# An attention stage whose row maxima enter the query operand in four VectorE steps instead of six

## The chip, the cores and the metric

One core of a Trainium2 chip runs the whole program. The metric is the device time of one execution in microseconds (us), as the median of several. Five engines work side by side and meet only at semaphores: TensorE (PE in the profile, with PEld for its weight loads), VectorE (DVE), ScalarE (ACT), GpSimd (POOL) and SyncE (SP), which issues the transfers here.

## What is computed

The block takes x of shape 8 x 512 x 128. It applies a modulated layer norm and a gated delta-rule attention, then a second modulated norm and a transformer block with softmax attention and a mixture of experts. The part that matters here is the softmax attention of that second block, cut to its core:

```python
h = rmsnorm(X, norm1_w)                       # B, S = 8, 512; D_MODEL = 128
q = (h @ wq).reshape(B, S, 16, 8)             # 16 heads of width 8
k = (h @ wk).reshape(B, S, 16, 8)
v = (h @ wv).reshape(B, S, 16, 8)
scores = jnp.einsum('bshd,bthd->bhst', q, k) / sqrt(8)
attn = jax.nn.softmax(scores, axis=-1)        # subtract the row's maximum, exp, divide by the sum
ctx = jnp.einsum('bhst,bthd->bshd', attn, v)
```

## The kernel before

A loop of four passes takes the batch two sequences at a time. A pass runs `delta_net`, then `attention`, `attention_output` and `experts`, each closed by a barrier of all engines. Only `attention` is changed.

**Operands in slots.** The products of queries and keys need almost float32 precision, and TensorE is given bfloat16. So each float32 number is split into three bfloat16 parts (high, middle, last), and for every token and head there is a slot of 64 bfloat16 numbers, eight groups of eight. The tiles are `q_slots` (`t.qs`) and `k_slots` (`t.kx`). `Q_EIGHTS` and `K_EIGHTS` say which groups hold which part. One product over 64 rows then adds up the needed products of parts. Two groups are zeroed at the start (L1642). In one of them, three places from `MAX_AT` = 40 hold 1 on the keys' side (L1645). The queries' side gets the three parts of minus the row maximum there, so that a second product of the same operands gives score minus maximum.

**The start of a pass.** TensorE makes queries, keys and values of both sequences (L1526). ScalarE copies them out (L1566) and writes the high parts (L1568). `parts` makes the rest in four steps: number minus high part into `qk_rest` (L1412), that cast into the middle groups (L1413), the rest minus the middle part again into `qk_rest` (L1414), and that cast into the last group (L1415). VectorE does this for the queries of the first sequence. GpSimd does it for the keys of the first, then the queries and the keys of the second. `turned` (L1465) then transposes slots on TensorE, eight blocks a call, and ScalarE (L1578) and VectorE (L1649) copy them out as `q_T` and `k_T`.

**Groups of four heads.** The order is written out by hand, for two sequences times four groups, so eight groups a pass and 32 in all. For a group, `maxima` (L1481) computes all scores a first time, in eight calls of two matmuls, and `largest` on VectorE (L1624) reduces each call's 128 x 1024 numbers to row maxima. `into_queries` (L1632 to L1637) then writes the maxima into `q_slots`. `again` on TensorE (L1492) waits for that, and transposes the group's slots anew. `copied_again` on ScalarE (L1583) replaces the group's part of `q_T`. Then come `score` (L1505, 16 a group, into a ring of three PSUM banks), Exp on ScalarE (L1608), and `values` (L1519), which multiplies by the values and a column of ones.

The groups overlap. While one is scored, TensorE also issues the maxima of the next, spread between its scores. Around the change of groups TensorE's order is: score 15, a `maxima` call, `again` of the next group, `values` of the last four scores, then the next group's first three scores. On VectorE, the eight reductions of a group are followed by `into_queries`, and then by the next group's reductions, whose first two lie ready.

Of the kernel before, what the change touches and what calls it, by code (L numbers as in the profile page):

```python
# [1363 lines left out]
def attention(nc, t):  # L1364
# [24 lines left out]
    LAST = len(GROUPS) * TQ - 1  # L1389
    ring = []  # L1390
    for M in range(LAST + 1):
        ring += [("again", M // TQ)] * (M % TQ == 0) + [("score", 4 * M + e) for e in range(4)]
    place = {job: k for k, job in enumerate(ring)}
# [26 lines left out]
    def score_bank(kind, n):  # L1420
        return sc[place[kind, n] % RING]
# [11 lines left out]
    with nc.Block() as block:  # L1433
# [10 lines left out]
        def _(pe):  # L1444
# [23 lines left out]
            def maxima(u):  # L1468
                if u >= len(GROUPS) * EACH:
                    return  # L1470
                s, g = GROUPS[u // EACH]
                q, h2 = u % EACH // 2, 2 * g + u % 2
# [5 lines left out]
                if u == len(GROUPS) // 2 * EACH:  # L1478
                    pe.wait_ge(tr_ok, 3 * TQ)
                for r in range(2):  # L1480
                    m = pe.matmul(mb[u % 2][:, r, :], t.qT[rows2[r], s, h2, q * 128:(q + 1) * 128], t.kT[rows2[r], s, h2, :],  # L1481
                                  start=True, stop=True)
                m.then_inc(max_ps, 1)

            def again(i):
                s, g = GROUPS[i]
                pe.wait_ge(neg_ok, i + 1)
                emptied(pe, "again", i)
                for q in range(TQ):
                    for b in range(2):  # L1490
                        at = 8 * q + 2 * g + b
                        m = pe.transpose(as_blocks(score_bank("again", i))[:, 2 * q + b, :], blocks(s, 0)[:, at * 128:(at + 1) * 128], t.identb[:, :])  # L1492
                m.then_inc(again_ps, 1)

            def score(n):
                M, e = divmod(n, 4)
                if M > LAST:
                    return
                i, keys = divmod(M, TQ)
                s, g = GROUPS[i]  # L1500
                h2, r = 2 * g + e // 2, e % 2
# [3 lines left out]
                pe.matmul(score_bank("score", n)[:, :], t.kT[rows2[r], s, h2, keys * 128:(keys + 1) * 128], t.qT[rows2[r], s, h2, :],  # L1505
                          start=True, stop=True).then_inc(sc_ps, 1)

            def values(M):
                i, keys = divmod(M, TQ)
                s, g = GROUPS[i]  # L1510
                pe.wait_ge(exp_ok, 4 * (M + 1))
                if not keys:
                    if M:
                        pe.wait_ge(cx_ok, M // TQ)
# [3 lines left out]
                for j in range(4):  # L1518
                    last = pe.matmul(cx[32 * j:32 * j + 32, :], t.va[:, s, keys, 4 * g + j, :], pt[:, M % PR, j, :],  # L1519
                                     start=keys == 0, stop=keys == TQ - 1)  # L1520
                last.then_inc(cx_ps, 1)
# [10 lines left out]
            pe.wait_ge(k0_ok, TQ)  # L1532
            for u in range(EACH):
                maxima(u)
                turned(2 * TQ + u)
            maxima(EACH)
            maxima(EACH + 1)
            again(0)
            for n in range(RING):
                score(n)  # L1540
            for M in range(LAST + 1):
                i, m = divmod(M, TQ)
                u = EACH * (i + 1) + 2 + 2 * m
                if not m:
                    maxima(u)
                score(4 * M + 3)
                if m < TQ - 1:
                    score(4 * M + 4)
                    maxima(u + 1)
                    score(4 * M + 5)  # L1550
                    maxima(u + 2)
                    score(4 * M + 6)
                    values(M)
                else:
                    maxima(u + 1)
                    if i + 1 < len(GROUPS):
                        again(i + 1)
                    values(M)
                    for e in range(RING):
                        score(4 * M + 4 + e)  # L1560

        @block.scalar
        def _(a):
# [16 lines left out]
            def copied_again(i):  # L1580
                s, g = GROUPS[i]
                a.wait_ge(again_ps, i + 1)
                a.activation(t.qT[:, s, 2 * g:2 * g + 2, :].rearrange("p b (q t) -> p q b t", q=TQ),  # L1583
                             as_blocks(score_bank("again", i)).rearrange("p (q b) t -> p q b t", q=TQ), ACT.Copy).then_inc(again_ok, 1)

            def context(G):
                s, g = divmod(G, 4)
                a.wait_ge(cx_ps, TQ * (G + 1))
                a.activation(t.cx[:, g, :, s, :], cx[:, :].rearrange("p (c t) -> p c t", c=TILES), ACT.Copy).then_inc(cx_ok, 1)

# [10 lines left out]
            copied_again(0)  # L1601
            for M in range(LAST + 1):
                if M >= PR:
                    a.wait_ge(cx_ps, M - PR + 1)
                for e in range(4):
                    n = 4 * M + e
                    a.wait_ge(sc_ps, n + 1)
                    a.activation(pt[:, M % PR, e, :], score_bank("score", n)[:, :], ACT.Exp).then_inc(exp_ok, 1)  # L1608
                    if e == 1 and M and M % TQ == 0:
                        context(M // TQ - 1)  # L1610
                if M % TQ == TQ - 1 and M < LAST:
                    copied_again(M // TQ + 1)
            context(LAST // TQ)

        @block.vector
        def _(v):
# [3 lines left out]
            def largest(u):  # L1620
                s, g = GROUPS[u // EACH]
                q, h = u % EACH // 2, 4 * g + 2 * (u % 2)
                v.wait_ge(max_ps, u + 1)
                v.tensor_reduce(mx[:, s, q, h:h + 2], mb[u % 2][:, :, :], AX, ALU.max).then_inc(max_ok, 1)  # L1624

            def into_queries(i):
                s, g = GROUPS[i]
                hs = slice(4 * g, 4 * g + 4)
                q = t.qs[:, s, :, :].rearrange("p (q h) z -> p q h z", q=TQ)[:, :, hs, :]
                m = mx[:, s, :, hs]  # L1630
# [19 lines left out]
            for i in range(len(GROUPS)):  # L1650
                for u in range(EACH * i, EACH * (i + 1)):
                    largest(u)
                into_queries(i)
# [413 lines left out]
```

## Time and profile before

| | us |
|---|---|
| median of three runs | 3049.96 (3049.11 to 3058.96) |
| profiled execution, its own time | 3054.62 |
| its span in the trace | 3053.0 |
| mean granted TensorE clock over the span | 0.864 of full speed |
| four attention stages, first matmul to the next stage's first | 129.24, 126.51, 128.96, 129.25 |
| `TENSOR_REDUCE` L1624 on VectorE | 303.8 busy, 256 instructions |
| Exp L1608 on ScalarE | 268.4 busy, 512 instructions |
| `DVE q_slots L1637` waited for by TensorE at L1492 | 13.6, at 32 places |

The span is cut by attention stages that begin at 535.70, 1289.20, 2041.00 and 2795.28 us. An engine's busy share over the whole span says little, since the stages have different limits; what counts is which wait ends last in the attention stage.

### The profile page before, as it was taken

Reading aid. Unit: us, or ns where it says so; the run is one execution under the profiler, and the core shown is the slowest. Engines: PE = TensorE matmul, PEld = TensorE weight load, DVE = VectorE, ACT = ScalarE, POOL = GpSimd, SP = SyncE. Lnnn points to the kernel's source line nnn. Section 1 sums busy time; section 2 is a strip of 40 time slices with the busy share of each in tenths; the row PEclk is TensorE's granted clock in tenths of the full one; section 3 lists DMA queues with packets and bytes.
Section 4 is the critical chain, followed back from the end, with each engine's and each line's share of the span. In section 5 each row is a group of like instructions: output and inputs, shape, how many; then the busy total and the mean of one; then the engine's idle time right before and its main releaser. Section 6 shows DMA issues by size and latency. Waiting matters only on the chain. (4 is left out here: it accounts for less than half of the span.)

```text
span 3053.0 us, 75788 instructions
## 1 busy us (share of the span) xinstructions
PE 2377.0 (78%) x31979; PEld 1557.6 (51%) x32011; DVE 1836.9 (60%) x3872; ACT 1439.9 (47%) x2495; POOL 1047.2 (34%) x1381
## 2 busy tenths in 40 slices
PE   3788886879678888687957888768795788876888
PEld 1466665336346656523635666652363556665245
DVE  3666555766457564585555666458555557636845
ACT  3455542762444553285245455338424545533742
POOL 2554553200145554410034555440003556444000
PEclk7799887899779888899977898779997779887999
DMA  2000000010000000001000000000100000000010
GB/s 58 2 2 2 2 2 1 1 54 1 9 2 2 2 2 3 1 1 54 1 8 2 2 2 2 3 1 1 54 1 9 2 2 2 3 2 1 1 54 8
DMA packets 35724, 27.83 MB, mean 9 GB/s; under 512 B 5022, under 2 KB 34726, under 8 KB 35366
## 3 DMA queue, kind: packets, MB, share of 16 engines
q1 hardware_dynamic: 35366, 22.75, 2.7%
q8 instruction: 262, 4.29, 0.6%
q14 instruction: 96, 0.79, 0.1%
HBM read 20.65 MB, written 2.10 MB: 7 GB/s over the span
## 5 line engine op out<-in xcount | busy, mean ns | idle before, releaser
L1054 DVE SCALAR_TENSOR_TENSOR conv_acc<-conv_ps,taps,conv_acc 128x506 f32<-128x506 f32 (+2 forms) x576 | 427.9, 744 | 129.9 <-ACT conv_acc L846 118.9
L1624 DVE TENSOR_REDUCE row_max<-max_ps 128x2 f32<-128x1024 f32 x256 | 303.8, 1221 | 41.5 <-PE max_ps L1481 39.6
L1608 ACT ACTIVATE probs<-sT_ps 128x512 f32<-128x512 f32 x512 | 268.4, 614 | 53.1 <-PE sT_ps L1505 53.0
L561 PE MATMUL conv_ps<-hT,w_kqv 128*128 128x512 f32 x384 | 252.6, 745 | 9.4 <-DVE conv_acc L1054 5.2
L1863 ACT ACTIVATE gate_silu<-gate_ps 128x512 f32<-128x512 f32 x144 | 85.5, 597 | 265.4 <-PE up_ps L1802 264.1
L846 ACT ACTIVATE conv_acc<-conv_ps,taps 128x512 f32<-128x512 f32 x192 | 131.5, 685 | 156.6 <-PE conv_ps L561 155.9
L577 PE MATMUL work_ps<-ident,conv_out 128*128 128x128 f32 x768 | 141.9, 315 | 70.6 <-ACT conv_out L863 48.9
L1183 DVE TENSOR_TENSOR o_sq<-work_ps,mod_rows 128x128 f32<-128x128 f32 x64 | 18.6, 290 | 288.9 <-PE work_ps L790 288.9
L1505 PE MATMUL sT_ps<-q_T,k_T 64*128 64x512 bf16 x512 | 159.1, 401 | 41.5 <-ACT probs L1608 29.1
L1341 POOL TENSOR_TENSOR o_var<-o_var,minus_half 128x6 f32<-128x6 f32 x64 | 125.6, 1962 | 184.6 <-DVE o_var L1174 184.6
L1266 POOL TENSOR_TENSOR seg_rhs<-g,tri 128x512 f32<-128x512 f32 x48 | 50.3, 1048 | 396.5 <-DVE g L1025 241.7
L1283 POOL TENSOR_TENSOR kq_ss<-kq_ss,minus_half 128x16 f32<-128x16 f32 x48 | 139.2, 2899 | 131.7 <-DVE kq_ss L1079 131.2
L1907 DVE TENSOR_TENSOR hidden<-up_ps,gate_silu 128x512 f32<-128x512 f32 x144 | 98.4, 690 | 127.9 <-ACT gate_silu L1863 127.4
L1338 POOL TENSOR_TENSOR o_sq<-o_tile 128x768 f32<-128x768 f32 x64 | 93.8, 1466 | 224.2 <-ACT o_tile L978 155.0
L577 PEld LDWEIGHTS work_ps<-ident,conv_out 128*128 128x128 f32 x768 | 102.6, 161 | 132.3 <-ACT conv_out L863 68.1
L715 PE MATMUL us<-wg,h_tiles 128*128 128x384 f32 x256 | 115.3, 579 | 55.3 <-DVE state L1163 55.3
L1505 PEld LDWEIGHTS sT_ps<-q_T,k_T 64*128 64x128 bf16 x512 | 36.8, 94 | 236.6 <-ACT probs L1608 188.2
L1800 PE MATMUL gate_ps<-h2T,gate_up_w 128*128 128x512 f32 x288 | 152.6, 612 | 4.3 <-DVE hidden L1907 4.3
L1811 PEld LDWEIGHTS down_ps<-down_w,hidden 128*128 128x128 f32 x1152 | 139.3, 192 | 32.5 <-issue 31.6
L1802 PE MATMUL up_ps<-h2T,gate_up_w 128*128 128x512 f32 x288 | 149.2, 600 | 0.0
L1718 POOL COPY x_ffn<-x 128x1024 f32<-128x1024 f32 x4 | 4.2, 1041 | 422.7 <-POOLq L58 422.7
L863 ACT ACTIVATE conv_out<-conv_acc 128x512 f32<-128x512 f32 x192 | 120.3, 626 | 56.6 <-DVE conv_acc L1054 56.2
(347 smaller groups left out, 5634.3 us busy)
## 6 DMA issues: line engine op xcount, KB each, us to landing
gate_up_w<-in_L_ffn_e_gate SPq DMA_DIRECT2D x4, 1024.0 KB, 5.5
gate_up_w<-in_L_ffn_e_up SPq DMA_DIRECT2D x4, 1024.0 KB, 7.9
down_w<-in_L_ffn_e_down SPq DMA_DIRECT2D x8, 512.0 KB, 8.7
x<-in_L_attn_hidden_states SPq DMA_DIRECT2D x10, 256.0 KB, 3.9
out<-h_ffn SPq DMA_DIRECT2D x16, 128.0 KB, 2.5
w_kqv<-in_L_attn_Wv SPq DMA_DIRECT2D x1, 768.0 KB
wg<-in_L_attn_Wg SPq DMA_DIRECT2D x1, 768.0 KB
wo<-in_L_attn_Wo SPq DMA_DIRECT2D x1, 768.0 KB
```

The lines of the kernel that those rows point to most:

```text
L561: pe.matmul(conv(b), t.w[:, w * 128:(w + 1) * 128], t.hT[:, :, PAD + start:PAD + start + N], start=True, stop=True).then_inc(conv_ps, 1)
L577: m = pe.transpose(o[:, c * 128:(c + 1) * 128], sl[:, b % 2, c, :, :].rearrange("p s t -> p (s t)"), t.ident[:, :])
L846: a.activation(ac[:, b % 2, :, :], conv(b), ACT.Copy, scale=t.taps[:, w, PAD:PAD + 1]).then_inc(conv_init, 1)
L1054: ve.scalar_tensor_tensor(out=ac[:, b % 2, :, d:N], in0=conv(b)[:, :, 0:N - d], scalar=t.taps[:, w, j:j + 1], in1=ac[:, b % 2, :, d:N], op ...
L1283: g_.tensor_tensor(flat, flat, t.mhalf[:, 0:4 * HALF], ALU.pow).then_inc(rs_done, 1)
L1341: g_.tensor_tensor(ov[:, :], ov[:, :], t.mhalf[:, 0:HU], ALU.pow).then_inc(rstd_done, 1)
L1505: pe.matmul(score_bank("score", n)[:, :], t.kT[rows2[r], s, h2, keys * 128:(keys + 1) * 128], t.qT[rows2[r], s, h2, :], start=True, stop=T ...
L1608: a.activation(pt[:, M % PR, e, :], score_bank("score", n)[:, :], ACT.Exp).then_inc(exp_ok, 1)
L1624: v.tensor_reduce(mx[:, s, q, h:h + 2], mb[u % 2][:, :, :], AX, ALU.max).then_inc(max_ok, 1)
L1800: pe.matmul(gp[k % 3][:, :], t.wgu[:, e, 0, f * 128:(f + 1) * 128], t.h2T[:, b * 512:(b + 1) * 512], start=True, stop=True)
L1802: pe.matmul(up[k % 3][:, :], t.wgu[:, e, 1, f * 128:(f + 1) * 128], t.h2T[:, b * 512:(b + 1) * 512], start=True, stop=True).then_inc(gu_ps, 1)
L1811: m = pe.matmul(bank("down", n)[:, c * 128:(c + 1) * 128], hid[:, n % 2, f, c * 128:(c + 1) * 128], t.wdn[:, e, f, :], start=f == 0, stop= ...
```

## The change

The row maxima are kept as they are and no longer negated in place. Instead, the three places of the keys' slots hold -1 where they held +1. So `into_queries` loses its multiplication by -1 (L1632). Its last step, which subtracted into `max_rest` (L1636) and cast that into the slots (L1637), becomes one subtraction written straight to the slots in bfloat16. The same is done in `parts`: the second subtraction (L1414) writes straight into the last group, and the cast behind it (L1415) is gone, once on VectorE and three times on GpSimd in each pass.

The rest of the edit writes the order in terms of tables (`GROUPS` with a first head and a size, `STEPS`, `SCORES`, `MAXIMA`, `FIRST`, `BEGIN`, `SPREAD`), which would also allow groups of two heads. `GROUPS` holds eight groups of four, as before.

```diff
-    GROUPS = [(s, g) for s in range(2) for g in range(4)]
-    EACH = 2 * TQ
+    GROUPS = [(s, h, 4) for s in range(2) for h in range(0, AH, 4)]
+    STEPS = [(i, keys) for i in range(len(GROUPS)) for keys in range(TQ)]
+    SCORES = [(M, e) for M, (i, _) in enumerate(STEPS) for e in range(GROUPS[i][2])]
+    MAXIMA = [(i, q, h) for i, (s, at, n) in enumerate(GROUPS) for q in range(TQ) for h in range(at, at + n, 2)]
+    FIRST = [sum(n for _, _, n in GROUPS[:i]) * TQ // 2 for i in range(len(GROUPS) + 1)]
+    BEGIN = [sum(n for _, _, n in GROUPS[:i]) * TQ for i in range(len(GROUPS) + 1)]
+    SPREAD = {(4, 4): (-1, 1, 2, 5, 6, 9, 10, 12), (4, 2): (1, 5, 9, 12), (2, 2): (-1, 1, 3, 4), (2, 4): (-1, 0, 1, 2, 3, 4, 5, 6)}
...
         link(eng.tensor_tensor(groups(r), groups(X), hi, ALU.subtract))
         link(eng.tensor_copy(*spread(r, s, w, 1)))
-        link(eng.tensor_tensor(groups(r), groups(r), mid, ALU.subtract))
-        return eng.tensor_copy(*spread(r, s, w, 2))
+        return eng.tensor_tensor(e[:, :, (Q_EIGHTS, K_EIGHTS)[w][2].start, :], groups(r), mid, ALU.subtract)
...
+            for i, (s, h, n) in enumerate(GROUPS):
+                due = SPREAD[n, GROUPS[i + 1][2]] if i + 1 < len(GROUPS) else ()
+                u = FIRST[i + 1] + 2
+                if -1 in due:
                     maxima(u)
+                for k in range(n * TQ):
+                    if BEGIN[i] + k + RING < BEGIN[i + 1]:
+                        score(BEGIN[i] + k + RING)
+                    if k in due:
+                        maxima(u + due.index(k))
+                    if k % n == n - 1 and k < n * TQ - 1:
+                        values(TQ * i + k // n)
+                if i + 1 < len(GROUPS):
+                    again(i + 1)
+                values(TQ * i + TQ - 1)
+                for e in range(RING):
+                    score(BEGIN[i + 1] + e)
...
-                v.wait_ge(max_ok, EACH * (i + 1))
-                mlink(v.tensor_scalar(m, m, -1.0, None, ALU.mult))
+                m, rest = mx[:, s, :, hs], mr[:, :, 0:n]
+                v.wait_ge(max_ok, FIRST[i + 1])
                 mlink(v.tensor_copy(q[:, :, :, MAX_AT], m))
-                mlink(v.tensor_tensor(mr[:, :, :], m, q[:, :, :, MAX_AT], ALU.subtract))
-                mlink(v.tensor_copy(q[:, :, :, MAX_AT + 1], mr[:, :, :]))
-                mlink(v.tensor_tensor(mr[:, :, :], mr[:, :, :], q[:, :, :, MAX_AT + 1], ALU.subtract))
-                v.tensor_copy(q[:, :, :, MAX_AT + 2], mr[:, :, :]).then_inc(neg_ok, 1)
+                mlink(v.tensor_tensor(rest, m, q[:, :, :, MAX_AT], ALU.subtract))
+                mlink(v.tensor_copy(q[:, :, :, MAX_AT + 1], rest))
+                v.tensor_tensor(q[:, :, :, MAX_AT + 2], rest, q[:, :, :, MAX_AT + 1], ALU.subtract).then_inc(neg_ok, 1)
...
-                        v.memset(t.kx[:, s, :, MAX_AT:MAX_AT + 3], 1.0).then_inc(blank, 1)
+                        v.memset(t.kx[:, s, :, MAX_AT:MAX_AT + 3], -1.0).then_inc(blank, 1)
```

## Rows read from the trace of the kernel before

**Rows 1.** Stretches: start:end, length, each engine's busy us (x instructions), granted clock, DMA.

```profile
535.70:664.94 129.24, 106.76 (x753) 38.84 (x753) 95.01 (x126) 100.30 (x167) 15.36 (x14) 0.93 0.00 1
...
1289.20:1415.71 126.51, 104.57 (x753) 37.24 (x753) 94.22 (x126) 99.97 (x167) 15.35 (x14) 0.95 0.00 1
```

**Rows 2.** Timeline around one change of groups: start us, us, engine, line, work, [idle before].

```profile
601.63 0.18 DVE L1632 TENSOR_SCALAR row_max<-row_max 128x16 f32<-128x16 f32 x1
...
602.11 0.60 PE L1481 MATMUL max_ps<-k_T,q_T 64*128 64x512 bf16 x2
...
602.53 0.60 ACT L1608 ACTIVATE probs<-sT_ps 128x512 f32<-128x512 f32 x1 [0.33 <-PE sT_ps L1505]
602.54 0.18 DVE L1636 TENSOR_TENSOR max_rest<-max_rest,q_slots 128x16 f32<-128x16 f32 x1
602.76 0.20 DVE L1637 CAST q_slots<-max_rest 128x16 bf16<-128x16 f32 x1
...
603.02 0.62 PE L1492 MATMUL sT_ps<-ident_bf,q_slots 128*128 128x128 bf16 x8 [0.31 <-DVE q_slots L1637]
...
603.57 1.07 PE L1519 MATMUL ctx_ps<-probs,v_and_one 128*32 128x512 f32 x8
603.68 1.02 ACT L1583 ACTIVATE q_T<-sT_ps 128x1024 bf16<-128x1024 bf16 x1 [0.55 <-PE sT_ps L1492]
...
604.76 0.60 PE L1505 MATMUL sT_ps<-q_T,k_T 64*128 64x512 bf16 x3
```

**Rows 3.** TensorE's timeline: the transposes of `again` at four of 32 places.

```profile
565.04 1.04 PE L1492 MATMUL sT_ps<-ident_bf,q_slots 128*128 128x128 bf16 x8 [0.98 <-DVE q_slots L1637]
579.34 0.62 PE L1492 MATMUL sT_ps<-ident_bf,q_slots 128*128 128x128 bf16 x8 [0.32 <-DVE q_slots L1637]
591.18 0.62 PE L1492 MATMUL sT_ps<-ident_bf,q_slots 128*128 128x128 bf16 x8 [0.31 <-DVE q_slots L1637]
650.38 0.62 PE L1492 MATMUL sT_ps<-ident_bf,q_slots 128*128 128x128 bf16 x8 [0.52 <-DVE q_slots L1637]
```

**Rows 4.** Timeline of the start of the first pass.

```profile
541.92 0.85 DVE L1412 TENSOR_TENSOR qk_rest<-qk_f,q_slots 128x512 f32<-128x512 f32 x1 [3.19 <-ACT q_slots L1568]
...
544.38 0.98 DVE L1414 TENSOR_TENSOR qk_rest<-qk_rest,q_slots 128x512 f32<-128x512 f32 x1
...
545.39 1.26 DVE L1415 CAST q_slots<-qk_rest 128x512 bf16<-128x512 f32 x1
...
546.80 0.61 PE L1465 MATMUL sT_ps<-ident_bf,q_slots 128*128 128x128 bf16 x8 [3.08 <-DVE q_slots L1415]
...
552.99 0.39 PE L1481 MATMUL max_ps<-k_T,q_T 64*128 64x512 bf16 x2 [0.83 <-ACT q_T L1578]
```

**Rows 5.** Groups by line: work xcount | busy us, mean ns | idle before.

```profile
L1738 DVE TENSOR_TENSOR sq_c<-h_ffn 128x512 f32<-128x512 f32 x8 | 5.5, 692 | 0.3
```

**Rows 6.** Timeline of the start of the second pass.

```profile
1297.88 0.98 DVE L1414 TENSOR_TENSOR qk_rest<-qk_rest,q_slots 128x512 f32<-128x512 f32 x1
1298.90 0.43 DVE L1415 CAST q_slots<-qk_rest 128x512 bf16<-128x512 f32 x1
...
1299.47 0.61 PE L1465 MATMUL sT_ps<-ident_bf,q_slots 128*128 128x128 bf16 x8 [1.85 <-DVE q_slots L1415]
...
1304.08 0.39 PE L1481 MATMUL max_ps<-k_T,q_T 64*128 64x512 bf16 x2 [0.83 <-ACT q_T L1578]
```

**Rows 7.** Timeline where the second sequence's keys are ready, first pass.

```profile
558.48 0.61 POOL L1415 CAST k_slots<-qk_rest 128x512 bf16<-128x512 f32 x1
...
560.13 3.49 DVE L1624 TENSOR_REDUCE row_max<-max_ps 128x2 f32<-128x1024 f32 x3 [0.48 <-PE max_ps L1481]
```

**Rows 8.** Stretches of 2 us each, columns as in the first group: the granted clock.

```profile
545.00:547.00 2.00, 0.20 (x4) 0.23 (x5) 1.62 (x2) 0.00 (x0) 1.82 (x2) 1.00 0.01 4
...
549.00:551.00 2.00, 2.00 (x22) 2.00 (x20) 0.69 (x1) 1.32 (x2) 0.45 (x1) 0.50 0.00 0
...
1301.00:1303.00 2.00, 2.00 (x39) 1.98 (x37) 1.57 (x3) 2.00 (x4) 1.86 (x3) 1.00 0.00 0
```

More of the change, by code:

```diff
@@ L1386, in attention @@
     rows2 = [slice(0, 64), slice(64, 128)]
-    GROUPS = [(s, g) for s in range(2) for g in range(4)]
-    EACH = 2 * TQ
-    LAST = len(GROUPS) * TQ - 1
+    GROUPS = [(s, h, 4) for s in range(2) for h in range(0, AH, 4)]
[5 more added lines that the diff above has]
+    SPREAD = {(4, 4): (-1, 1, 2, 5, 6, 9, 10, 12), (4, 2): (1, 5, 9, 12), (2, 2): (-1, 1, 3, 4), (2, 4): (-1, 0, 1, 2, 3, 4, 5, 6)}
     ring = []
-    for M in range(LAST + 1):
-        ring += [("again", M // TQ)] * (M % TQ == 0) + [("score", 4 * M + e) for e in range(4)]
+    for n, (M, e) in enumerate(SCORES):
+        ring += [("again", STEPS[M][0])] * (e == 0 and STEPS[M][1] == 0) + [("score", n)]
     place = {job: k for k, job in enumerate(ring)}
@@ L1468, in maxima @@
             def maxima(u):
-                if u >= len(GROUPS) * EACH:
+                if u >= len(MAXIMA):
                     return
-                s, g = GROUPS[u // EACH]
-                q, h2 = u % EACH // 2, 2 * g + u % 2
+                i, q, h = MAXIMA[u]
+                s = GROUPS[i][0]
                 if u >= 2:
@@ L1477, in maxima @@
                     pe.wait_ge(va_ok, 1)
-                if u == len(GROUPS) // 2 * EACH:
+                if u == FIRST[[s for s, _, _ in GROUPS].index(1)]:
                     pe.wait_ge(tr_ok, 3 * TQ)
                 for r in range(2):
-                    m = pe.matmul(mb[u % 2][:, r, :], t.qT[rows2[r], s, h2, q * 128:(q + 1) * 128], t.kT[rows2[r], s, h2, :],
+                    m = pe.matmul(mb[u % 2][:, r, :], t.qT[rows2[r], s, h // 2, q * 128:(q + 1) * 128], t.kT[rows2[r], s, h // 2, :],
                                   start=True, stop=True)
@@ L1489, in again @@
                 for q in range(TQ):
-                    for b in range(2):
-                        at = 8 * q + 2 * g + b
-                        m = pe.transpose(as_blocks(score_bank("again", i))[:, 2 * q + b, :], blocks(s, 0)[:, at * 128:(at + 1) * 128], t.identb[:, :])
+                    for b in range(n // 2):
+                        at = 8 * q + h // 2 + b
+                        m = pe.transpose(as_blocks(score_bank("again", i))[:, n // 2 * q + b, :], blocks(s, 0)[:, at * 128:(at + 1) * 128], t.identb[:, :])
                 m.then_inc(again_ps, 1)
             def score(n):
-                M, e = divmod(n, 4)
-                if M > LAST:
+                if n >= len(SCORES):
                     return
-                i, keys = divmod(M, TQ)
-                s, g = GROUPS[i]
-                h2, r = 2 * g + e // 2, e % 2
+                M, e = SCORES[n]
+                i, keys = STEPS[M]
+                s, h = GROUPS[i][0], GROUPS[i][1] + e
                 if not keys and not e:
@@ L1504, in score @@
                 emptied(pe, "score", n)
-                pe.matmul(score_bank("score", n)[:, :], t.kT[rows2[r], s, h2, keys * 128:(keys + 1) * 128], t.qT[rows2[r], s, h2, :],
-                          start=True, stop=True).then_inc(sc_ps, 1)
+                pe.matmul(score_bank("score", n)[:, :], t.kT[rows2[h % 2], s, h // 2, keys * 128:(keys + 1) * 128],
+                          t.qT[rows2[h % 2], s, h // 2, :], start=True, stop=True).then_inc(sc_ps, 1)
             def values(M):
-                i, keys = divmod(M, TQ)
-                s, g = GROUPS[i]
-                pe.wait_ge(exp_ok, 4 * (M + 1))
+                i, keys = STEPS[M]
+                s, h, n = GROUPS[i]
+                pe.wait_ge(exp_ok, BEGIN[i] + n * (keys + 1))
                 if not keys:
                     if M:
-                        pe.wait_ge(cx_ok, M // TQ)
+                        pe.wait_ge(cx_ok, i)
                     else:
@@ L1517, in values @@
                         pe.wait_ge(ones, 1)
-                for j in range(4):
-                    last = pe.matmul(cx[32 * j:32 * j + 32, :], t.va[:, s, keys, 4 * g + j, :], pt[:, M % PR, j, :],
+                for j in range(n):
+                    p = 32 * ((h + j) % 4)
+                    last = pe.matmul(cx[p:p + 32, :], t.va[:, s, keys, h + j, :], pt[:, M % PR, j, :],
                                      start=keys == 0, stop=keys == TQ - 1)
@@ L1532, in _ @@
             pe.wait_ge(k0_ok, TQ)
-            for u in range(EACH):
+            for u in range(FIRST[1]):
                 maxima(u)
-                turned(2 * TQ + u)
-            maxima(EACH)
-            maxima(EACH + 1)
+                for k in range(2 * TQ // FIRST[1]):
+                    turned(2 * TQ + 2 * TQ // FIRST[1] * u + k)
+            maxima(FIRST[1])
+            maxima(FIRST[1] + 1)
             again(0)
@@ L1580, in copied_again, with context @@
             def copied_again(i):
-                s, g = GROUPS[i]
+                s, h, n = GROUPS[i]
                 a.wait_ge(again_ps, i + 1)
[L1583 to L1589, printed above, removed]
+                a.activation(t.qT[:, s, h // 2:(h + n) // 2, :].rearrange("p b (q t) -> p q b t", q=TQ),
+                             as_blocks(score_bank("again", i))[:, 0:TQ * n // 2, :].rearrange("p (q b) t -> p q b t", q=TQ),
+                             ACT.Copy).then_inc(again_ok, 1)
+            def context(i):
+                s, h, n = GROUPS[i]
+                o = slice(32 * (h % 4), 32 * (h % 4 + n))
+                a.wait_ge(cx_ps, TQ * (i + 1))
+                a.activation(t.cx[o, h // 4, :, s, :], cx[o, :].rearrange("p (c t) -> p c t", c=TILES), ACT.Copy).then_inc(cx_ok, 1)
             ready(0, 1)
@@ L1601, in _ @@
             copied_again(0)
-            for M in range(LAST + 1):
-                if M >= PR:
+            for n, (M, e) in enumerate(SCORES):
+                i, keys = STEPS[M]
+                if M >= PR and not e:
                     a.wait_ge(cx_ps, M - PR + 1)
[L1605 to L1613, printed above, removed]
+                a.wait_ge(sc_ps, n + 1)
+                a.activation(pt[:, M % PR, e, :], score_bank("score", n)[:, :], ACT.Exp).then_inc(exp_ok, 1)
+                if i and not keys and e == 1:
+                    context(i - 1)
+                if n + 1 == BEGIN[i + 1] and i + 1 < len(GROUPS):
+                    copied_again(i + 1)
+            context(len(GROUPS) - 1)
         @block.vector
@@ L1650, in _ @@
             for i in range(len(GROUPS)):
-                for u in range(EACH * i, EACH * (i + 1)):
+                for u in range(FIRST[i], FIRST[i + 1]):
                     largest(u)
```

31 lines of the change are left out of this document (5 added, 26 removed).

## The prediction, as it was written before the changed kernel ran

> **What bounds the kernel now.** I read the stretches first, cut at the attention stages. Such a stage is 129.24 us long in the first pass and 126.51 us in the second [rows 1]; the table shows 128.96 and 129.25 for the others. So the edit can reach only about 514 of 3053 us, and the rest of a pass should keep its length. In a stage VectorE is busy 95.0, ScalarE 100.3 and TensorE 106.8 of 129.2 us [rows 1]. None of them is the bound by itself; they pace one another, and what an edit is worth is read from the handoffs.
>
> Next I read the timeline around one change of groups [rows 2]. VectorE runs the six steps from 601.63 to 602.96. TensorE's last work ahead, a maxima call, ends at 602.71, and `again` begins at 603.02, 0.31 us of idle later, released by the last of the six. Behind it stand ScalarE's copy at 603.68, which found ScalarE idle for 0.55 us, and the next scores at 604.76. VectorE is late here though it has slack elsewhere. The reader is to see that the chain six steps, transposes, copy, scores crosses three engines and that each waits for the one before it.
>
> TensorE's timeline shows this at all 32 places [rows 3]: 0.97 or 0.98 us of idle at the first group of each pass, 0.31 or 0.32 at the next six (24 in all), 0.52 or 0.53 at the last. From one to the next is 11.84 us (579.34 to 591.18), but 14.30 us behind the first.
>
> Last I read the starts of the passes [rows 4, 6, 7, 8].
>
> **The change part by part.** All times are of the profiled execution.
>
> *Six steps to four.* The steps take 1.33 us from 601.63 to 602.96, 0.22 each with their gaps [rows 2]. The multiplication goes. The last subtraction and the cast become one subtraction into bfloat16 slots; the trace has no such step, but its two ends are a subtraction (0.18) and a cast into the same places (0.20). I take the upper, 0.20. The chain becomes 0.90 us, and 0.43 is saved (0.43 to 0.45).
>
> - First group of a pass. TensorE has 0.98 us of idle there, so all of it counts: 4 x 0.43 = 1.7 us.
> - The 24 middle places. What is late next is TensorE itself: its last work ends 0.31 us before `again` begins. But the chip starts a next matmul slightly before the modelled end of the last: `values` begins at 603.57, while the transposes end at 603.64 [rows 2]. That is 0.07 more, so I take 0.38 of the 0.43. The bounds are 0 (below) and 0.43: 24 x 0.38 = 9.1 us. Is there cover behind it? `values` of the last four scores waits for the Exp that runs from 602.53 to 603.13. It would begin at 603.19 where it now begins at 603.57, so it can just move by the whole 0.38. ScalarE's copy would move from 603.68 to 603.30, again behind that Exp. Both just fit, with 0.06 and 0.17 us to spare.
> - The last of each pass has 0.52 of idle, so VectorE's 0.43 counts in full: 4 x 0.43 = 1.7 us.
>
> Behind `into_queries`, the two waiting reductions of VectorE start sooner too, which nothing needs.
>
> *Straight writes in `parts`, VectorE.* TensorE waits 3.08 us for the cast's end at 546.65 [rows 4]. The two steps that become one begin at 544.38, 2.27 us earlier. One subtraction of 128 x 512 is 0.98 (the same step with a float32 result), 0.85 (the one at 541.92, which also reads bfloat16 slots [rows 4]) or 0.692 with nothing beside it [rows 5]. The cast's 1.26 falls beside GpSimd's next step, and the cast is 0.43 where that starts later, in the second pass [rows 6]. I take 0.85, the kin that has GpSimd working beside it: 1.42 saved, with bounds 1.29 and 1.58. In the second pass 1.45 becomes 0.85, so 0.60. The third and fourth passes look like the first. 3 x 1.42 + 0.60 = 4.9 us.
>
> *Straight writes in `parts`, GpSimd.* Of its three casts a pass, the first two end ahead of what needs them. The third, keys of the second sequence, ends at 559.09 (558.48 + 0.61). Transposes and a maxima call follow, and VectorE sits idle 0.48 us before its reductions at 560.13 [rows 7]. With 0.61 taken away, VectorE goes from reduction to reduction: 0.48 a pass, as the chain behind it is VectorE's own up to `into_queries`. 4 x 0.48 = 1.9 us. If GpSimd's subtraction into slots costs as much more as its cast took, this is 0.
>
> *-1 for +1, and the tables.* The fill at the start is the same instruction with another constant, and lies in VectorE's wait for ScalarE of 3.19 us [rows 4]. Followed through, the tables give TensorE and ScalarE the same order, waits and shapes for eight groups of four. 0 from both sides: no instruction is added or moved past another.
>
> *The clock behind the long wait.* In the first pass TensorE's wait of 3.08 us is followed by a granted clock of 0.50, 1.2 GHz instead of 2.4, at 549 to 551, where it was 1.00 at 545 to 547 [rows 8]. From the first transpose to the first maxima call it takes 6.19 us (546.80 to 552.99 [rows 4]). In the second pass the wait is 1.85 us, the clock stays at 1.00 [rows 8], and the same work takes 4.61 us (1299.47 to 1304.08 [rows 6]). The third and fourth are like the first, wait and all. The change shortens their waits from 3.08 to 1.66 us, less than that of the pass that kept its clock. So I count 3 x 1.58 = 4.7 us more, with bounds 0 and 4.7.
>
> The Trainium skill, "TensorE: Matmul & The Clock Gate", Part 1, speaks against counting on this: what the array has done of late sets its clock, but it is judged in intervals that run on by themselves, so the same wait can cost the clock once and not another time. By the four passes, the sum would have this term; by the page it may drop out in any of them.
>
> **Sum.** 1.7 + 9.1 + 1.7 + 4.9 + 1.9 + 4.7 = 24.0 us. The profiled execution took 3054.62, so 3030.6. It was 4.7 us over the median of 3049.96, which I put down to its own clock; against the median the forecast is **3026 us**.
>
> **The rivals.**
>
> - *The clock falls all the same.* For it: it falls in three of four passes, and the stretch behind the first `again` has it too. Against it: the pass with the short wait. The term 4.7 goes: 19.3, so 3030.7 us.
> - *The middle places give nothing.* TensorE's next work waits for the last Exp as well, with 0.06 us to spare [rows 2]; if that wait takes over, or if TensorE is not ready before 603.02, only the ends of the passes gain. Against it: ScalarE's idle 0.55 and TensorE's 0.31. 24.0 - 9.1 = 14.9 gives 3035.1 us; without the clock's term, 3039.8.
> - *More clock comes back.* Behind the first `again` of a pass the groups lie 14.30 instead of 11.84 us apart [rows 3], partly for the low clock. If the shorter waits ahead keep it up there, up to 4 x 2.4 = 9.8 more: 3016 us.
> - *It ends slower.* The mechanism is the clock again, in the steady groups. A group at low clock takes 2.46 us more (14.30 against 11.84). Being slower by 0.3% needs 9 us over the old time, so 33 us against the forecast, or 13 of the 28 steady groups at low clock. TensorE is busy for most of a steady group, and that gets no less; little speaks for it.
> - *The change does nothing.* That would need VectorE's handoffs to be covered everywhere; the idle of TensorE at all 32 places speaks against it. It is the case of the middle places carried on to the ends, within 0.3%.
>
> **How the numbers follow.** About 0.3%, 9.1 us, is what a measurement of this kernel can tell from no change: faster is under 3040.8 us, slower over 3059.1. Chances: forecast 0.46, its own range 3022 to 3030; clock falls all the same 0.22; middle places give nothing 0.15, mostly still under 3040.8; more clock 0.08; nothing 0.05; slower 0.04. The range reaches from the case of more clock to that of the middle places without the clock's term, 3017 to 3041, and leaves out somewhat under 2 in 10. Faster 0.86, same 0.10, slower 0.04.
>
> **What would show it.** In the changed profile the lines of L1632 and L1415 are gone, and the step that writes the last part of the maxima is about 0.20 us. TensorE's idle before `again` is near 0 at the 24 middle places, near 0.55 at the first and 0.1 at the last, and groups lie 11.46 us apart. The wait before the first transposes is 1.7 us (1.2 in the second pass), with the clock at 1.00 behind it and 4.6 us to the first maxima call in all passes. VectorE's idle of 0.48 is gone. An attention stage takes 122 to 123 us where it took 129, and the stretches between them stay within 1 us of 625.
>
> It would be wrong if the subtraction into slots took much longer than its kin, if groups stayed at 11.84, or if the stretches outside attention moved by several us with the clock.

## The result, and the profile after

The changed kernel took 3032.16 us (median of 5 runs, 3022.92 to 3035.98). The kernel before took 3050.62 beside it (5 runs, 3049.11 to 3058.96). The ratio is 0.9936, with an interval of 0.9917 to 0.9955: 0.6% faster, 18.5 us. In a second comparison the same kernel gave 0.9941 (0.9925 to 0.9957). The forecast of 3026 is 6 us too low; the range and the sign hold.

The profiled execution took 3030.09 us with a span of 3028.5, against 3054.62 and 3053.0. Its four attention stages together take 490.02 us instead of 513.96, so 23.9 less. All that lies outside them takes 2538.5 instead of 2539.0.

Stretches of the changed kernel: the time ahead of the first stage, the first stage, what follows it, the second stage. Columns as in [rows 1].

```profile
0.00:541.97 541.97, 385.55 (x6742) 280.27 (x6742) 306.40 (x697) 236.26 (x416) 247.54 (x358) 0.86 0.04 10
541.97:663.40 121.43, 103.77 (x753) 36.83 (x753) 90.71 (x109) 100.02 (x167) 13.03 (x11) 0.95 0.00 1
663.40:1288.84 625.44, 487.42 (x7247) 350.09 (x7247) 359.79 (x830) 258.71 (x454) 244.86 (x323) 0.85 0.03 9
1288.84:1411.83 122.99, 105.81 (x753) 37.13 (x753) 90.72 (x109) 100.02 (x167) 13.04 (x11) 0.93 0.00 1
```

The stages are 129.24 and 126.51 in [rows 1]. VectorE has 109 instructions in a stage instead of 126. GpSimd has 11 instead of 14. ScalarE is as busy as before.

The change of groups, timeline of the changed kernel (answers to [rows 2]):

```profile
590.56 0.20 DVE L1633 CAST q_slots<-row_max 128x16 bf16<-128x16 f32 x1
...
591.26 0.23 DVE L1636 TENSOR_TENSOR q_slots<-max_rest,q_slots 128x16 bf16<-128x16 f32 x1
...
591.57 0.62 PE L1495 MATMUL sT_ps<-ident_bf,q_slots 128*128 128x128 bf16 x8
...
592.12 1.06 PE L1522 MATMUL ctx_ps<-probs,v_and_one 128*32 128x512 f32 x8
...
592.23 1.02 ACT L1584 ACTIVATE q_T<-sT_ps 128x1024 bf16<-128x1024 bf16 x1 [0.17 <-PE sT_ps L1495]
```

The chain lasts 0.93 us (590.56 to 591.49) instead of 1.33. The row of the transposes has no idle mark any more: TensorE comes to `again` when the slots are just ready. ScalarE's idle ahead of its copy is 0.17 instead of 0.55.

The transposes of `again` at four places (answers to [rows 3]):

```profile
567.20 0.67 PE L1495 MATMUL sT_ps<-ident_bf,q_slots 128*128 128x128 bf16 x8 [0.58 <-DVE q_slots L1636]
580.11 0.62 PE L1495 MATMUL sT_ps<-ident_bf,q_slots 128*128 128x128 bf16 x8
591.57 0.62 PE L1495 MATMUL sT_ps<-ident_bf,q_slots 128*128 128x128 bf16 x8
...
648.84 0.62 PE L1495 MATMUL sT_ps<-ident_bf,q_slots 128*128 128x128 bf16 x8
```

From 580.11 to 591.57 is 11.46, where it was 11.84. The first interval is 12.91 instead of 14.30. Here the transposes take 0.67, not 1.04, which is the mark of the higher clock.

The start of the first pass, timeline (answers to [rows 4, 7]):

```profile
550.65 0.69 DVE L1418 TENSOR_TENSOR q_slots<-qk_rest,q_slots 128x512 bf16<-128x512 f32 x1
...
551.49 0.61 PE L1468 MATMUL sT_ps<-ident_bf,q_slots 128*128 128x128 bf16 x8 [1.45 <-DVE q_slots L1418]
...
556.10 0.39 PE L1484 MATMUL max_ps<-k_T,q_T 64*128 64x512 bf16 x2 [0.83 <-ACT q_T L1579]
...
560.39 1.16 POOL L1418 TENSOR_TENSOR k_slots<-qk_rest,k_slots 128x512 bf16<-128x512 f32 x1
560.42 5.75 DVE L1625 TENSOR_REDUCE row_max<-max_ps 128x2 f32<-128x1024 f32 x5 [0.41 <-PE max_ps L1484]
```

TensorE's wait is 1.45 us instead of 3.08, and it takes 4.61 us from the first transposes to the first maxima call instead of 6.19. VectorE runs five reductions in one block, where an idle of 0.48 cut them after two. GpSimd's last subtraction, which is now also the last step of the keys, ends at 561.55.

Summed over the four passes:

| part of a stage | forecast | measured |
|---|---|---|
| start to first transposes | -4.9 | -5.5 (1.58, 0.75, 1.58, 1.58) |
| transposes to first maxima (clock) | -4.7 | -4.7 |
| first maxima to first `again` | -3.6 | -3.8 |
| first to second `again` | -1.5 | -3.3 |
| the 20 steady intervals | -7.6 | -7.6 |
| last interval | -1.7 | -1.6 |
| last `again` to the stage's end | 0 | **+2.6** |

The last row was not foreseen. It is 14.55 us in all passes before, and 14.56, 15.86, 14.55 and 15.85 after. Stretches of 2 us from the tail of the second pass, after; first the one that begins 12 us before the stage's end:

```profile
1399.83:1401.83 2.00, 1.50 (x6) 0.39 (x10) 0.00 (x0) 2.00 (x5) 0.00 (x0) 0.66 0.00 0
1401.83:1403.83 2.00, 2.00 (x11) 0.13 (x3) 0.00 (x0) 0.39 (x1) 0.00 (x0) 0.50 0.03 8
1403.83:1405.83 2.00, 1.64 (x12) 0.28 (x11) 0.00 (x0) 1.99 (x4) 0.00 (x0) 0.98 0.01 4
```

The granted clock falls to 0.50, which is 1.2 GHz, and returns. Before, it stays at 1.00 in the tail of each pass:

```profile
656.94:658.94 2.00, 1.53 (x12) 0.28 (x11) 0.00 (x0) 1.99 (x4) 0.00 (x0) 1.00 0.01 4
```

### The profile page after: what moved, and what is told of

The parts are those of the page before. It is cut to its first block and busy times, and to the rows that moved or that the text cites. A ratio compares the mean times of both kernels' runs of the same rounds, so it can differ in the third digit from the quotient of the medians.

```text
span 3028.5 us, 75740 instructions
## 1 busy us (share of the span) xinstructions
PE 2371.9 (78%) x32011; PEld 1547.4 (51%) x32011; DVE 1820.2 (60%) x3804; ACT 1441.2 (48%) x2495; POOL 1039.6 (34%) x1369
## 5 line engine op out<-in xcount | busy, mean ns | idle before, releaser
L586 PE MATMUL work_ps<-ident,keys_work 128*128 128x128 f32 x576 | 100.9, 308 | 58.5 <-DVE keys_work L1091 29.6
```

## The experiments

Each ratio is against the kernel before on the same chip. "Steady" is the interval between two `again` in the middle of a pass, "tail" the time from the last `again` to the stage's end. Two kernels do one part of the change alone, and one has only its tables. The longer wait, the 22 matmuls and both kernels with three steps were timed once each, beside 3039.82 for the kernel before, so their traces are read and not their times.

**Tables alone.** The new tables, with six steps, casts and +1 put back.

```diff
-        return eng.tensor_tensor(e[:, :, (Q_EIGHTS, K_EIGHTS)[w][2].start, :], groups(r), mid, ALU.subtract)
+        link(eng.tensor_tensor(groups(r), groups(r), mid, ALU.subtract))
+        return eng.tensor_copy(*spread(r, s, w, 2))
...
+                mlink(v.tensor_scalar(m, m, -1.0, None, ALU.mult))
...
-                v.tensor_tensor(q[:, :, :, MAX_AT + 2], rest, q[:, :, :, MAX_AT + 1], ALU.subtract).then_inc(neg_ok, 1)
+                mlink(v.tensor_tensor(rest, rest, q[:, :, :, MAX_AT + 1], ALU.subtract))
+                v.tensor_copy(q[:, :, :, MAX_AT + 2], rest).then_inc(neg_ok, 1)
...
-                         v.memset(t.kx[:, s, :, MAX_AT:MAX_AT + 3], -1.0).then_inc(blank, 1)
+                         v.memset(t.kx[:, s, :, MAX_AT:MAX_AT + 3], 1.0).then_inc(blank, 1)
```

> The changed kernel with both edits to the arithmetic put back, so that only the tables of groups and steps differ from before. My theory: same instructions, so attention stages of 126.5 to 129.3 us as before and ratio 1.000. Rival, that the place of the code in memory moves the stretches outside attention: attention as before, but the total some us off.

Measured: 3051.09, ratio 1.0004 (0.9991 to 1.0018). Steady 11.84, tails 14.55. The tables cost nothing. In this execution two of the four passes, not one, have the short wait (1.92 and 1.84) and 4.61 us behind it; with the long waits (3.11) it is 6.19.

**Four steps alone.** Only the first hunk of the edit above, the casts in `parts`; then once more as a repeat.

> The changed kernel with the four-step `parts` put back, so that only the row maxima's steps differ from before. My theory, that the handoffs add up: 24 middle places at 0.38 us, 4 first and 4 last at 0.4 us, 12.3 us less than before in the four attention stages, groups 11.46 us apart, the wait before the first transposes back at 3.1 us with the low clock behind it, total ratio 0.996. Rival, that the steps need the clock of the shorter wait: under 9 us.

> The kernel of steps_only once more. Its timed runs were 1 to 2 us under before, while in its profiled execution the handoffs gave what I counted. My theory, that handoffs 0.38 us shorter are there in every execution and the rest is the clock's: groups 11.46 us apart again, low clock behind the wait of 3.1 us, ratio 0.996 to 0.998. Rival, that the steps alone are worth nothing here: ratio 0.999 to 1.001 again, with the clock lower outside attention than before.

Measured: 3047.45, ratio 0.9992 (0.9971 to 1.0013), and 3051.99, ratio 0.9999 (0.9983 to 1.0014), 12 runs each. The intervals leave room for a gain of 9 and of 5 us, not for the 12.5 that the prediction has for this part, nor for the ratios of 0.996 to 0.998 that were expected. Yet the profile has every handoff as the sum says: steady 11.46 and the first `again` 0.39 sooner. The first start of a pass, in TensorE's timeline:

```profile
553.56 0.61 PE L1469 MATMUL sT_ps<-ident_bf,q_slots 128*128 128x128 bf16 x8 [3.14 <-DVE q_slots L1419]
554.00 0.82 PE L1469 MATMUL ctx_ps<-ident_bf,k_slots 128*128 128x128 bf16 x8
554.62 1.06 PE L1469 MATMUL max_ps<-ident_bf,q_slots 128*128 128x128 bf16 x8
```

The wait stays long and the groups of eight transposes slow from 0.61 to 1.06 us. All four passes of the first execution did this (pass two of the kernel before did not), and the tail of the third took 18.33 us. Stretches of its last 8 us and a little beyond:

```profile
2159.42:2161.42 2.00, 1.74 (x8) 0.30 (x9) 0.00 (x0) 1.77 (x4) 0.00 (x0) 0.50 0.00 0
2165.42:2167.42 2.00, 0.51 (x5) 0.04 (x1) 0.00 (x0) 0.60 (x1) 0.03 (x1) 0.50 0.00 0
2169.42:2171.42 2.00, 2.00 (x11) 2.00 (x10) 1.36 (x6) 0.00 (x0) 0.00 (x0) 0.50 0.92 302
```

The attention stages sum to 508.15, 5.8 less than before: 12.0 gained from the first maxima call to the last `again`, less 2.4 for pass two's wait and clock and 3.8 for the tail. The repeat shows how far this goes from one execution to the next: its profiled one took 3027.09, with one short wait, all tails 14.55 and 15 us less outside attention, while its median was 3051.99. The mean granted clock of its 12 runs is 0.8657 (0.8662 in the first set) against 0.8715 to 0.8719 before. Within those first 12 runs the time falls by some 19 us for each 0.01 of clock (correlation -0.84), and by 17 in the repeat; within the 29 runs of the kernel before beside them it falls by only 4 (-0.30). So a clock lower by 0.0053 goes with anything from 2 to 10 us. Whether the missing gain went to the clock is not shown.

**Straight writes in `parts` alone.** The other hunks of the edit.

> The changed kernel with the six steps for the row maxima and +1 put back, so that only `parts` differs from before. My theory: 5.4 us from the wait before the first transposes, 1.9 us from GpSimd's third part, 4.7 us from the clock that no longer falls behind the shorter wait, 12.0 us less than before in the attention stages, groups still 11.84 us apart, ratio 0.996. Rival, that the clock was chance: 7.3 us.

Measured: 3044.62, ratio 0.9977 (0.9962 to 0.9991), 12 runs: 7 us faster. Mean clock 0.8677. The start of the first pass:

```profile
548.50 0.61 PE L1468 MATMUL sT_ps<-ident_bf,q_slots 128*128 128x128 bf16 x8 [1.48 <-DVE q_slots L1418]
548.95 0.61 PE L1468 MATMUL ctx_ps<-ident_bf,k_slots 128*128 128x128 bf16 x8
```

It takes 9.52 to the transposes and 4.61 behind them in all four passes, and the first `again` comes 0.56 sooner. The stages gain 12.5 us by this, where 11.5 was forecast, and one tail (17.01) gives back 2.5.

**The whole change once more.** The changed kernel without an edit.

> The changed kernel once more, beside the others. My theory: attention stages sum to 490 us against 514 before, and the total is lower by as much, 24 us, give or take what the clock does outside attention. Rival for the 18.5 us between the first medians: something outside attention takes back about 5 us, and then the stretches outside attention add up to more than before in this run too.

Measured: 3032.85, ratio 0.9941 (0.9925 to 0.9957). Attention 488.39, waits 1.19 to 1.59, 4.61 four times, one tail of 15.86. Mean clock of the runs 0.8672. The two parts, each with the tables in it, make 0.9992 x 0.9977 / 1.0004 = 0.9965, while the whole gives 0.9941. That would be 7 us more than their sum, but the intervals of these ratios are too wide to tell it from nothing.

**Is it the wait that drops the clock?** First, the changed kernel with its wait made long again by a fill on VectorE; second, the kernel before with its long wait filled by matmuls (22, then 12; the trace has two instructions for each, as they are float32).

```diff
+        if (s, w) == (0, 0):
+            link(eng.memset(idle[:, :], 1.0))
...
+            for k in range(12):
+                pe.matmul(sc[2][:, 0:HID], t.h1T[:, 0, 0:128], t.wqkv[:, 0:HID], start=True, stop=True)
```

> The changed kernel with a fill of an unused 128 x 1536 tile on VectorE before its last subtraction, which lengthens TensorE's wait by 1.6 us to about that of before. My theory: the clock falls again behind it in most passes, and such a pass takes 1.6 + 1.6 = 3.2 us more. Rival: the clock stays, and a pass takes 1.6 us more.

> The kernel before with 22 more matmuls of 128 x 128 into an unused bank behind the ones that make queries, keys and values, so that TensorE works through most of its 3.1 us wait; nothing else differs. My theory, that the idle wait makes the clock fall: clock 1.00 behind the wait in all passes, 4.6 us from first transpose to first maxima call where it was 6.2, attention stages sum to about 509 us, 4.7 less. Rival, that the clock falls there for another reason or by chance: 6.2 us in several passes.

> As wait_filled, with 12 more matmuls instead of 22, so that they end ahead of the cast and delay nothing. My theory: first transposes 11.1 us from the stage's start as before, clock 1.00 and 4.6 us to the first maxima call in all passes, attention stages sum to about 508 us, ratio 0.998. Rival: the clock falls all the same, 6.2 us, and nothing is gained.

TensorE's timeline with the wait made longer, in the changed kernel:

```profile
547.66 0.61 PE L1471 MATMUL sT_ps<-ident_bf,q_slots 128*128 128x128 bf16 x8 [3.31 <-DVE q_slots L1421]
548.11 1.01 PE L1471 MATMUL ctx_ps<-ident_bf,k_slots 128*128 128x128 bf16 x8
548.92 1.06 PE L1471 MATMUL max_ps<-ident_bf,q_slots 128*128 128x128 bf16 x8
```

And with it filled by 12 matmuls, in the kernel before:

```profile
551.77 1.39 PE L1530 MATMUL sT_ps<-wqkv,h1T 128*128 128x128 f32 x11
553.51 0.61 PE L1465 MATMUL sT_ps<-ident_bf,q_slots 128*128 128x128 bf16 x8 [0.35 <-DVE q_slots L1415]
553.96 0.61 PE L1465 MATMUL ctx_ps<-ident_bf,k_slots 128*128 128x128 bf16 x8
554.40 0.61 PE L1465 MATMUL max_ps<-ident_bf,q_slots 128*128 128x128 bf16 x8
```

The longer wait (3.25 to 3.33) gives 6.19 us in all four passes; one run took 3041.94. The filled wait gives 4.61 in all four, with 22 matmuls and with 12, and with 12 matmuls the release is not moved: 11.10 to the transposes. With 22 it is moved by 1.65, as the filler ran over the wait's end (one run, 3060.27). So the wait is the cause of the low clock right behind it. Over the fourteen profiled executions, 16 passes had a wait of 3.06 to 3.33 us and lost the clock, 40 had 1.92 or less and kept it.

But with 12 matmuls the whole kernel took 3071.84 us: ratio 1.0056 (1.0036 to 1.0077), slower where 0.998 was expected, although the filled wait gains 1.6 us in each of the three passes that had lost the clock. Its first tail, in stretches of 2 us (the stage ends at 673.83):

```profile
653.83:655.83 2.00, 1.47 (x17) 0.70 (x17) 0.86 (x5) 1.12 (x3) 0.00 (x0) 1.00 0.00 0
659.83:661.83 2.00, 2.00 (x11) 0.26 (x11) 0.00 (x0) 1.30 (x3) 0.00 (x0) 0.61 0.00 0
665.83:667.83 2.00, 1.74 (x8) 0.30 (x9) 0.00 (x0) 1.77 (x4) 0.00 (x0) 0.50 0.00 0
673.83:675.83 2.00, 2.00 (x10) 2.00 (x11) 0.57 (x3) 0.00 (x0) 1.25 (x2) 0.50 0.40 96
677.83:679.83 2.00, 2.00 (x20) 1.92 (x18) 1.86 (x9) 0.14 (x1) 0.00 (x0) 1.00 1.00 315
```

All four tails take 19.0 instead of 14.55, with nothing added there, and what lies outside attention grows from 2539.0 to 2551.8. The 12 matmuls stand 100 us ahead of the tail, and no other edit was made. Yet it is not the filling as such that takes the tail's clock: in the profiled execution with 22 matmuls at the same place all four tails took 14.55, and 2542.8 us lay outside attention. A stretch of the first of these tails:

```profile
664.00:666.00 2.00, 1.53 (x16) 0.33 (x11) 0.00 (x0) 1.68 (x5) 0.00 (x0) 1.00 0.00 0
```

**What binds the middle places now?** The third part of the maxima is left out (so the scores are shifted by rounded maxima); then the same with the last maxima call put behind `again`.

```diff
-                mlink(v.tensor_copy(q[:, :, :, MAX_AT + 1], rest))
-                v.tensor_tensor(q[:, :, :, MAX_AT + 2], rest, q[:, :, :, MAX_AT + 1], ALU.subtract).then_inc(neg_ok, 1)
+                v.tensor_copy(q[:, :, :, MAX_AT + 1], rest).then_inc(neg_ok, 1)
...
-                    if k in due:
+                    if k in due[:7]:
...
+                    maxima(u + 7)
```

> The changed kernel without the third part of the row maxima (left out of the computation), so `into_queries` has three steps and VectorE's chain ends 0.23 us sooner. My theory, that TensorE's own order now sets the middle places: groups stay 11.46 us apart. Rival, that VectorE's chain still sets them: about 11.25.

> As three_steps, the third part of the maxima left out, and the last call of `maxima` put behind `again` instead of ahead of it, so that TensorE is free for `again` 0.4 us sooner. If TensorE's order sets the middle places, `again` starts 0.2 us sooner; but `values` then waits for the last Exp, which I expect to take it all back: groups 11.4 to 11.6 us apart. Rival, that the transposes and copy are the path: 11.25.

The transposes of `again`, with three steps:

```profile
590.16 0.62 PE L1495 MATMUL sT_ps<-ident_bf,q_slots 128*128 128x128 bf16 x8
...
601.62 0.62 PE L1495 MATMUL sT_ps<-ident_bf,q_slots 128*128 128x128 bf16 x8
```

Still 11.46: TensorE's order binds, and a shorter chain on VectorE is worth nothing there. At the ends, where VectorE binds, the first `again` is 0.27 sooner and the last interval 0.19 shorter. With the call moved it is 11.38. TensorE's timeline there:

```profile
596.66 0.39 PE L1507 MATMUL sT_ps<-q_T,k_T 64*128 64x512 bf16 x1
596.98 0.62 PE L1495 MATMUL sT_ps<-ident_bf,q_slots 128*128 128x128 bf16 x8
597.53 0.39 PE L1484 MATMUL max_ps<-k_T,q_T 64*128 64x512 bf16 x2
597.85 1.06 PE L1522 MATMUL ctx_ps<-probs,v_and_one 128*32 128x512 f32 x8
598.85 0.60 PE L1507 MATMUL sT_ps<-q_T,k_T 64*128 64x512 bf16 x3
```

`again` begins 0.32 us behind the last score, where it is 0.53 in the changed kernel, so 0.21 sooner. But the next scores begin only 0.08 sooner, 2.19 behind it instead of 2.27. `values` now stands behind the moved call and ends at 598.91, when ScalarE's copy has been done since 598.66. Whether `values` waited for the last Exp, which was the expectation, or for the moved call is not told by these rows. The Exp ends at 597.69, and 0.32 behind the work ahead is also where `values` begins behind a score elsewhere (590.04 behind 589.72 in the changed kernel). The single runs took 3028.97 and 3031.63; seven of these eight tails are 15.85 to 15.88, and one is 18.86.

**Two attempts at a faster kernel.** A first group of two heads, so that the first `again` comes sooner; and extra matmuls behind the first `again` to hold the clock there.

```diff
-    GROUPS = [(s, h, 4) for s in range(2) for h in range(0, AH, 4)]
+    GROUPS = [(0, 0, 2), (0, 2, 2)] + [(s, h, 4) for s in range(2) for h in range(0, AH, 4)][1:]
```

```diff
+            pe.wait_ge(tr_ok, 3 * TQ)
+            for n in range(5):
+                pe.matmul(cx[:, :], t.kT[rows2[0], 0, 3, 0:128], t.qT[rows2[0], 0, 3, :], start=True, stop=True)
...
+                for n_ in range(5 if i == 0 else 0):
+                    pe.matmul(cx[:, :], t.kT[rows2[0], 0, 3, 0:128], t.qT[rows2[0], 0, 3, :], start=True, stop=True)
```

> The changed kernel with the first group of four heads as two groups of two, as its tables allow, so that the first `again` waits for four reductions instead of eight. I expect it to come no sooner than ScalarE's last copy of the second sequence's keys, 1 us sooner than now, and the ninth handoff to cost about as much: within 1 us a pass of the changed kernel. Rival, that the start is the reductions': 4 us a pass less.

> The changed kernel with five more matmuls into an unused bank behind the first `again` of a pass and five ahead of its fourth score, where TensorE waits. If the low clock there comes from those waits, the first two groups lie 12.7 us apart in every pass where they now lie 12.9 to 14.1, and the total is some 3 us less than the changed kernel's. Rival, that the low clock costs nothing there or comes from waits further back: no difference, or slower by the matmuls in the way.

Split: 3043.15, ratio 0.9968 (0.9955 to 0.9982). The first `again` comes 0.97 sooner, but there is one more change of groups. The first three intervals take 8.04, 10.08 and 11.71 where the changed kernel has 12.91 and 11.46, so a stage takes 125.9. The expectation had it within 1 us a pass of the changed kernel; it is 3 to 4.5 longer. Held: 3039.66, ratio 0.9956 (0.9942 to 0.9971). The extra matmuls lengthen the first interval to 14.2 to 15.1, and three of four tails take 18.3. The expectation had 12.7 and some 3 us gained; its rival came. Neither beats the changed kernel.

## Why the prediction was right, and where it was not

- **Middle places, 0.38 each.** As forecast, in every kernel with four steps. That TensorE's order is what is late next is shown by the three-step kernel. That something else stands close behind it is shown by the 11.38; whether it is the last Exp is not. The rival in which these places give nothing did not come about.
- **The long wait and the clock, 4.7.** As forecast: the wait went from 3.08 to 1.45 us and the clock held in all four passes, so the rival "the clock falls all the same" is out as a mechanism, though its 3030.7 lies closer to the median. The Trainium skill, "TensorE: Matmul & The Clock Gate", Part 1, has the clock judged in intervals that run on whatever the kernel does, and one kernel measured differently by where in them it starts. The prediction took from this that the same wait can cost the clock once and not another time. No run here shows that at this place, where 56 passes part cleanly by the length of the wait. The tail agrees with it better, with 14.55 in one pass and 15.86 in the next for the same work.
- **VectorE's part of `parts`, 4.9.** Mis-sized: 5.5. The subtraction into slots took 0.69 us in the step I priced at 0.85 by the kin that has GpSimd beside it. GpSimd was not beside it: its last step of the first keys ended at 550.06 and its next began at 551.44, while the subtraction ran from 550.65 to 551.34. The low bound of [rows 5], 0.692, was the right price.
- **GpSimd's third part, 1.9.** VectorE's idle of 0.48 is gone as forecast, and the kernel with the straight writes alone has the first `again` 0.56 sooner. The subtraction into slots took 1.16 us, so the rival price of a slower GpSimd did not come about.
- **First and last places.** The last step took 0.23, not 0.20, so the last interval gained 0.40, not 0.43.
- **"An attention stage takes 122 to 123 us".** 121.43, 122.99, 122.59, 123.01. The first interval gave 1.8 more than forecast, which is part of the rival "more clock", and the tails took 2.6.
- **The step that failed: the rest of the kernel keeps its clock.** I gave the tail no term, and the tails took 2.6 us back. I also held that the stretches outside would stay within 1 us of 625. They were 625.44, 621.94 and 620.63, and the stretch ahead of the first stage went from 535.70 to 541.97. In this one execution they cancel, so the stages' -23.9 is nearly the whole -24.5. The repeat of the same kernel has 535.69 ahead of the first stage and 624.08, 625.22 and 626.12 between them, so shifts of this size come without any edit. The forecast named this in its last sentence as what would make it wrong, but priced only the steady groups, not the tail.
- **The forecast against the median.** 24.0 was forecast against 18.5 and 18.8 measured. The profiled execution of the kernel before lay 4.0 us over its median of five runs and that of the changed kernel 2.1 below, so the two profiles lie 24.5 apart where the medians lie 18.5 apart. By the intervals the gain is 13.7 to 25.3 us, and 13.1 to 22.9 in the second comparison. So some 5 us are probably missing, and no more can be said. The clock's mean over the runs is lower, 0.8704 and then 0.8672 against 0.8715, but no run shows that this took them.

What stays open: why the tail loses clock after these edits, and what the clock outside attention does. The runs show that an edit at a stage's start can move it (12 matmuls there, +4.4 us in each of four tails, but 22 there nothing), and that it differs between executions of one kernel. The traces also show a sign of it at the stage's start. Every stage begins at 1.2 GHz. By the granted clock 2.4 comes back 4.9 to 5.2 us into the stage, or 5.8 to 6.0. Stretches from 5.2 to 5.8 us into the four stages of the changed kernel:

```profile
547.17:547.77 0.60, 0.60 (x8) 0.60 (x7) 0.00 (x0) 0.60 (x1) 0.54 (x2) 1.00 0.00 0
1294.04:1294.64 0.60, 0.60 (x5) 0.60 (x4) 0.00 (x0) 0.60 (x1) 0.54 (x2) 0.50 0.00 0
2038.97:2039.57 0.60, 0.60 (x7) 0.60 (x7) 0.00 (x0) 0.60 (x1) 0.54 (x2) 1.00 0.00 0
2782.19:2782.79 0.60, 0.60 (x5) 0.60 (x4) 0.00 (x0) 0.60 (x1) 0.54 (x2) 0.50 0.00 0
```

The second and the fourth, where it comes back late, are the two with the tail of 15.86. In the profiled executions of the changed kernel, its repeat, the straight writes alone and the longer wait, the six late stages of 16 are the six with a longer tail. It is not the whole cause: with three steps all four tails are longer, and only one of these stages is late. In the kernels that keep the cast, the four late stages of 24 are the four with the short wait. No run holds the tail's clock up and so prices it alone.

## What to carry to other kernels

Find the engine that is late next at each place before pricing a shorter chain: at a middle place the handoff paid 0.38 of 0.40 us and the next step of the same kind would pay nothing. A wait that drops TensorE's clock costs more than its own length (1.6 us here), but a gain at one such place can be lost at another (1.3 us in some tails here, 4.4 in all tails with 12 matmuls), so look at the granted clock of the later stretches too, and compare medians over many runs. One profiled execution can be 25 us below its own kernel's median; read from it which handoff moved, not how much time the change is worth.

## What the runs showed of the hardware

- A subtraction of 128 x 512 numbers, float32 minus bfloat16 slots, into bfloat16 slots took VectorE 692 ns with GpSimd idle beside it. The subtraction into float32 of [rows 5] took the same. GpSimd took 1.48 us for the keys of the first sequence and 1.16 for those of the second (the mean of both is 1320 ns):

```profile
L1418 DVE TENSOR_TENSOR q_slots<-qk_rest,q_slots 128x512 bf16<-128x512 f32 x4 | 2.8, 692 | 0.1
L1636 DVE TENSOR_TENSOR q_slots<-max_rest,q_slots 128x16 bf16<-128x16 f32 x32 | 7.4, 231 | 1.1
L1418 POOL TENSOR_TENSOR k_slots<-qk_rest,k_slots 128x512 bf16<-128x512 f32 x8 | 10.6, 1320 | 0.6
```

- The cast that this replaced took 1.26 or 1.27 us where GpSimd's next step had begun 0.21 to 0.35 us ahead of it, and it then ended 0.28 behind that step (20 of 24 passes in the kernels that keep it). It took 0.43 where that step began 0.06 to 0.19 behind the cast's start (4 passes). Where nothing fills the wait behind it, that wait was 3.1 or 1.8 to 1.9 us, and this differs between executions (none, one or two short ones of four passes). Each short one is worth 2.4 us: TensorE's transposes begin 0.83 sooner, and 1.58 is clock.
- Filling an idle wait on TensorE with 12 matmuls kept the clock behind it (1.6 us gained in three of four passes) and went with 4.4 us more in every tail 100 us later and 12.7 more outside attention, 0.56% slower as a whole. With 22 matmuls the tails stayed at 14.55.
